# One list of 136 expert blocks with one boundary block for each expert, in place of two lists of 144

**Profiler page.** How to read it: one execution, slowest core, us unless ns; L and a number is a source line. 1 busy time by engine, 2 the same in 40 slices (tenths; PEclk the granted TensorE clock), 3 DMA queues, 4 the chain that set the end, 5 groups by cost and what they waited for, 6 DMA issues and landing times.

```text
span 1543.1 us, 39402 instructions
## 1 busy us (share of the span) xinstructions
PE 1415.8 (92%) x11632; PEld 1263.5 (82%) x11633; DVE 1085.1 (70%) x3497; ACT 938.1 (61%) x1860; POOL 970.0 (63%) x917
## 2 busy tenths in 40 slices
PE   6998999998886999999989998898899999999993
PEld 5888999995554777777777776798899999999993
DVE  6786777776574688778678757766566666668883
ACT  4556878885665666656566555454455555557874
POOL 4777898893341147667677736777755555566661
PEclk9998999999997999999999989999999999999996
DMA  7540000005642002112111102222222222346654
GB/s 276 222 181 1 0 0 0 0 0 207 245 150 58 1 23 92 37 35 98 46 41 35 43 19 85 67 89 83 85 77 82 77 75 79 95 124 223 202 185 177
DMA packets 82831, 139.41 MB, mean 90 GB/s; under 512 B 14446, under 2 KB 59511, under 8 KB 82608
## 3 DMA queue, kind: packets, MB, share of 16 engines
q1 hardware_dynamic: 63024, 95.28, 18.8%
q0 software_dynamic: 17408, 34.65, 6.5%
q10 hardware_dynamic: 2304, 8.39, 1.4%
HBM read 74.03 MB, written 66.32 MB: 91 GB/s over the span
## 4 chain that ended last, share of the span: by engine, by line
PE 69%; DVE 12%; issue 6%; POOL 4%; ACT 4%; DMA 3%; DVEq 1%; ACTq 0%; SPq 0%; POOLq 0%
PE ps L1780 14%; PE ps L1762 11%; PE ps L1556 7%; PE ps L1663 7%; PE ps L1641 6%; PE ps L1565 4%; PE ps L1613 4%; PE ps L1572 4%; PE ps L1535 3%; PE ps L1543 2%; DVE maps L1265 2%; PE ps L1605 2%; POOL routed L788 2%; PE ps L1771 2%; DVE maps L1252 2%
## 5 line engine op out<-in xcount | busy, mean ns | idle before, releaser
L822 POOL DMA_INDIRECT expert_out<-maps x288 | 300.8, 1044 | 180.5 <-DVE maps L1486 114.2
L788 POOL DMA_INDIRECT routed<-maps x256 | 260.5, 1017 | 141.7 <-issue 80.5
L1780 PE MATMUL ps<-x_sb,maps 128*128 x2304 | 281.8, 276 | 7.8 <-ACT maps L999 3.9
L1780 PEld LDWEIGHTS ps<-x_sb,maps 128*128 128x128 f32 x2304 | 268.6, 192 | 9.8 <-issue 9.8
L1762 PE MATMUL ps<-in_parts,w_parts 128*128 128x256 f32 x1728 | 243.3, 291 | 13.9 <-DVE in_parts L1478 13.4
L1762 PEld LDWEIGHTS ps<-in_parts,w_parts 128*128 128x128 f32 x1728 | 216.5, 192 | 18.2 <-DVE in_parts L1478 17.5
L999 ACT ACTIVATE maps<-ps,maps 128x256 f32<-128x256 f32 x576 | 226.5, 483 | 0.8 <-PE ps L1762 0.7
L1641 PE MATMUL ps<-maps 128*128 128x512 f16 x768 | 189.2, 383 | 1.8 <-DVE maps L1260 1.7
L991 ACT CAST in_parts<-ps 128x256 fp32r<-128x256 f32 x144 | 53.5, 372 | 219.8 <-PE ps L1771 219.4
L937 ACT ACTIVATE maps<-ps,small 128x1024 f32<-128x1024 f32 x96 | 106.6, 1111 | 90.6 <-PE ps L1641 90.6
L1556 PE MATMUL ps<-x_sb 128*128 128x128 f32 x1024 | 137.5, 279 | 3.9 <-DVE x_sb L1141 3.8
(11 more groups left out here) (207 smaller groups left out, 2843.7 us busy)
## 6 DMA issues: line engine op xcount, KB each, us to landing
x_sb<-routed SPq DMA_DIRECT2D x144, 136.0 KB
maps<-expert_out SPq DMA_DIRECT2D x16, 1024.0 KB, 6.1
maps<-gate_conv SPq DMA_DIRECT2D x27, 512.0 KB, 3.7
x_sb<-in_x SPq DMA_DIRECT2D x6, 2048.0 KB, 10.3
gate_conv<-maps SPq DMA_DIRECT2D x16, 512.0 KB, 2.7
gate_conv<-x_sb SPq DMA_DIRECT2D x16, 512.0 KB, 2.6
out<-x_sb ACTq DMA_DIRECT2D x16, 512.0 KB, 2.7
expert_out<-maps POOLq DMA_INDIRECT x288
```

Source lines behind the costliest of these rows:

```text
L788: nc.gpsimd.indirect_dma_start(out=routed, out_offset=bass.IndirectOffsetOnAxis(ap=place_u[:, 1 - s, i:i + 1], axis=0), in_=route_rows[:, ...
L822: nc.gpsimd.indirect_dma_start(out=expert_out, out_offset=bass.IndirectOffsetOnAxis(ap=y_to[:, to, a:a + 1], axis=0), in_=y_rows[:, slot, ...
L1780: ins = nc.tensor.matmul(ps[:, 1, (s * SUB + a) * P:(s * SUB + a + 1) * P], hid[:, s, m, a * P:(a + 1) * P], w2[:, ds(e, 1), m * P:(m + 1) ...
```

**Timings so far.**

| | before |
|---|---|
| time, median of 3 runs | 1545.77 us (1541.09 to 1545.95) |
| profiled execution, its own time | 1545.02 us |
| its span | 1543.1 us |
| TensorE busy | 1415.8 us, 92% |
| VectorE busy | 1085.1 us, 70% |
| ScalarE busy | 938.1 us, 61% |
| GpSimd busy | 970.0 us, 63% |
| expert blocks | 144 |

**Computes.**

```python
probs = softmax(xt @ Wr + br)
top_p, top_idx = top_k(probs, 2)                 # 8 experts, 2 for each token
weights = top_p / top_p.sum(-1, keepdims=True)
xe = xn[None] * ln_g[:, None] + ln_b[:, None]    # xn: normalised tokens
h = gelu(einsum('end,edh->enh', xe, W1) + b1)    # D = 128, hidden 512
y = einsum('enh,ehd->end', h, W2) + b2
out = (weights[:, :, None] * y_of_the_two_chosen).sum(1)
```

**Patch.** Full blocks of the first 12 images come first, with no partly filled block among them: at least 96 - 8 = 88 of them are sure, and their table is made early. The other 48 blocks hold what of those is left over, the full and part blocks of all 16 images, and one boundary block for each expert; their table is made when all images are routed. The list has 128 + 8 = 136 blocks. Blocks 24 to 87 run in the rolled loop, 88 to 135 and the two steps behind are unrolled. A merge begins at block 108 and then every 9/4 blocks. The padding behind each region is stored once, ahead of block 88. On VectorE the second addition of a merge stands ahead of the first addition of the next. Cut to its core:

```diff
-PARTS = (12, 4)
-PART_IMAGE = (0, PARTS[0])
-REGION = [n * TOKENS + TOK for n in PARTS]
-FULL_BLOCKS = [n * TOP * TOKENS // TOK for n in PARTS]
-PART_BLOCKS = [-(-(n + EXPERTS - 1) // TURN) * TURN for n in FULL_BLOCKS]
-SPARE = [n - full for n, full in zip(PART_BLOCKS, FULL_BLOCKS)]
-PART_ROWS = [EXPERTS * r + n * TOK for r, n in zip(REGION, SPARE)]
-PART_ROW = (0, PART_ROWS[0])
-PART_BLOCK = (0, PART_BLOCKS[0])
-FFN_BLOCKS = sum(PART_BLOCKS)
+
+
+EARLY = 12
+REGION = IMAGES * TOKENS + TOK
+ALL_FULL = IMAGES * TOP * TOKENS // TOK
+FFN_BLOCKS = ALL_FULL + EXPERTS
+EARLY_FULL = EARLY * TOP * TOKENS // TOK
+EARLY_SURE = EARLY_FULL - EXPERTS
+EARLY_DONE = EARLY_FULL + EXPERTS
+SPARE_ROW = EXPERTS * REGION
+ROWS = SPARE_ROW + EXPERTS * TOK
 MERGE = 3
-MERGE_TURNS = PARTS[0] // MERGE
-MERGE_BLOCK = FFN_BLOCKS - MERGE_TURNS * TURN
-assert PARTS[0] % MERGE == 0 and MERGE_BLOCK == PART_BLOCK[1] + TURN
+MERGE_START = EARLY_DONE + 4
+assert EARLY_SURE % TURN == 0 and EARLY % MERGE == 0
 NOWHERE = 4.0 * COLS
+
+
+def merge_block(n):
+
+    return MERGE_START + n * 9 // 4
+
+
+def merging(i, lag):
+
+    return [n for n in range(EARLY) if isinstance(i, int) and i == merge_block(n) + lag]
...
-    with eng.Fori(0, PART_BLOCK[1] // TURN - first) as k:
+    with eng.Fori(0, EARLY_SURE // TURN - first) as k:
         for r in range(TURN):
-            step(k * TURN + (first * TURN + r), r, lambda q: True, None)
-    for i in range(PART_BLOCK[1], MERGE_BLOCK):
-        step(i, i % TURN, inside, None)
-    with eng.Fori(0, MERGE_TURNS) as k:
-        for r in range(TURN):
-            step(k * TURN + (MERGE_BLOCK + r), r, lambda q: True, k)
-    for i in range(FFN_BLOCKS, FFN_BLOCKS + LAG):
-        step(i, i % TURN, inside, None)
+            step(k * TURN + (first * TURN + r), r, lambda q: True)
+    for i in range(EARLY_SURE, FFN_BLOCKS + LAG):
+        step(i, i % TURN, inside)
 
 
...
-        MERGE_LOAD, MERGE_WEIGH, MERGE_FIRST = (1, 3, 5), (0, 2, 4), (0, 3, 5)
-        MERGE_SECOND, MERGE_TURN = (2, 4, 6), (3, 5, 7)
+        TABLE_STEP = EARLY + 2
+
+        SP_AHEAD = 3
+        MERGE_WEIGH, MERGE_FIRST, MERGE_SECOND, MERGE_TURN = 2, 2, 4, 5
...
-            def complete(g):
-                sp.wait_ge(tables, 2 * g + 2)
+            def early_rows():
+                sp.wait_ge(tables, 1)
+                for k in range(2):
+                    sp.wait_ge(scattered[k], SCATTERS * EARLY // 2)
+
+            def all_rows():
+                sp.wait_ge(tables, 3)
                 for e in range(EXPERTS):
-                    n = sp.value_load(counts_i[g][0:1, e:e + 1], min_val=0, max_val=PARTS[g] * TOKENS)
-                    behind_rows = routed[ds(n + (PART_ROW[g] + e * REGION[g]), TOK), :]
+                    n = sp.value_load(counts_i[0:1, e:e + 1], min_val=0, max_val=IMAGES * TOKENS)
+                    behind_rows = routed[ds(n + e * REGION, TOK), :]
                     sp.dma_start(behind_rows.rearrange("(t p) n -> p t n", p=P),
                                  padding.unsqueeze(1).to_broadcast([P, SUB, ROW])).then_inc(pads_stored, 16)
-                sp.wait_ge(spare_stored, 16 * len(PARTS))
-                sp.wait_ge(pads_stored, 16 * EXPERTS * (g + 1))
+                sp.wait_ge(spare_stored, 16)
+                sp.wait_ge(pads_stored, 16 * EXPERTS)
                 for k in range(2):
-                    sp.wait_ge(scattered[k], SCATTERS * (PART_IMAGE[g] + PARTS[g]) // 2)
-
-
-            def load(i, r, runs, k):
+                    sp.wait_ge(scattered[k], SCATTERS * IMAGES // 2)
+
+
+            def load(i, r, runs):
                 if not runs(i):
                     return
-                if isinstance(i, int) and i in PART_BLOCK:
-                    complete(PART_BLOCK.index(i))
-                row = sp.value_load(step_row_i[0:1, ds(i, 1)], min_val=0, max_val=sum(PART_ROWS) - TOK)
+                if isinstance(i, int) and i == 0:
+                    early_rows()
+                if isinstance(i, int) and i == EARLY_SURE:
+                    all_rows()
+                row = sp.value_load(step_row_i[0:1, ds(i, 1)], min_val=0, max_val=ROWS - TOK)
                 at_least(sp, in_ready, i - RING + 1)
                 sp.dma_start(in_rows[:, r % RING], routed[ds(row, TOK), :].rearrange("(p a) n -> p a n", a=SUB)
                              ).then_inc(in_loaded[r % RING], 16)
-                if k is not None:
-                    merge(k, r)
+                for n in merging(i, SP_AHEAD):
+                    if n == 0:
+                        results_stored(EARLY_DONE)
+                    load_pair(n, n % MERGE)
...
+            def whole_blocks(dst, link):
+                link(nc.vector.tensor_copy(blocks_i, dst))
+                link(nc.vector.tensor_single_scalar(blocks_i, blocks_i, TOK.bit_length() - 1,
+                                                    ALU.logical_shift_right))
+                link(nc.vector.tensor_copy(dst, blocks_i))
+
+            def early_table(e):
                 link = table_link
-                steps = slice(PART_BLOCK[g], PART_BLOCK[g] + PART_BLOCKS[g])
+                steps = slice(0, EARLY_FULL)
                 if e == 0:
                     dve.wait_ge(relu_done, IMAGES)
-                    dve.wait_ge(locate, (PART_IMAGE[g] + PARTS[g]) * LOCATE)
-                    link(nc.vector.tensor_tensor(blocks_f, base[g], region_row[g], ALU.subtract))
-                    nc.vector.tensor_copy(counts_i[g], blocks_f).then_inc(tables, 1)
+                    dve.wait_ge(locate, EARLY * LOCATE)
+                    link(nc.vector.tensor_tensor(full, base, region_row, ALU.subtract))
+                    whole_blocks(full, link)
+                    nc.vector.tensor_scalar(jump, full, -float(TOK), float(REGION), ALU.mult, ALU.add)
+                    nc.vector.memset(step_expert[:, steps], 0.0)
+                    nc.vector.tensor_scalar(step_row[:, steps], step_no[:, steps], float(TOK), None, ALU.mult)
+                    link(nc.vector.tensor_copy(blocks_end[:, 0:1], full[:, 0:1]))
+                else:
+                    link(nc.vector.tensor_tensor(blocks_end[:, e:e + 1], blocks_end[:, e - 1:e], full[:, e:e + 1],
+                                                 ALU.add))
+                if e < EXPERTS - 1:
+                    link(nc.vector.tensor_scalar(step_past[:, steps], step_no[:, steps], blocks_end[:, e:e + 1],
+                                                 None, ALU.is_ge))
+                    nc.vector.tensor_tensor(step_expert[:, steps], step_expert[:, steps], step_past[:, steps], ALU.add)
+                    link(nc.vector.scalar_tensor_tensor(step_row[:, steps], step_past[:, steps], jump[:, e:e + 1],
+                                                        step_row[:, steps], ALU.mult, ALU.add))
+                else:
+                    sure = slice(0, EARLY_SURE)
+                    nc.vector.tensor_copy(step_expert_i[:, sure], step_expert[:, sure])
+                    nc.vector.tensor_copy(step_row_i[:, sure], step_row[:, sure]).then_inc(tables, 1)
+
+            def late_table(e):
+                link = table_link
+                late = slice(EARLY_SURE, FFN_BLOCKS)
+                size = FFN_BLOCKS - EARLY_SURE
+
+                def crossing(first, expert_step, row_step):
+                    link(nc.vector.tensor_scalar(step_past[:, 0:size], late_no, first, None, ALU.is_ge))
+                    if expert_step == 1:
+                        nc.vector.tensor_tensor(late_expert, late_expert, step_past[:, 0:size], ALU.add)
+                    elif expert_step:
+                        nc.vector.scalar_tensor_tensor(late_expert, step_past[:, 0:size], float(expert_step),
+                                                       late_expert, ALU.mult, ALU.add)
+                    link(nc.vector.scalar_tensor_tensor(late_row, step_past[:, 0:size], row_step, late_row,
+                                                        ALU.mult, ALU.add))
+
+                if e == 0:
+                    dve.wait_ge(locate, IMAGES * LOCATE)
+                    link(nc.vector.tensor_tensor(blocks_f, base, region_row, ALU.subtract))
+                    nc.vector.tensor_copy(counts_i, blocks_f).then_inc(tables, 1)
                     link(nc.vector.tensor_scalar(blocks_f, blocks_f, float(TOK - 1), None, ALU.add))
-                    link(nc.vector.tensor_copy(blocks_i, blocks_f))
-                    link(nc.vector.tensor_single_scalar(blocks_i, blocks_i, TOK.bit_length() - 1,
-                                                        ALU.logical_shift_right))
-                    link(nc.vector.tensor_copy(blocks_f, blocks_i))
-                    nc.vector.tensor_scalar(jump, blocks_f, -float(TOK), float(REGION[g]), ALU.mult, ALU.add)
-                    nc.vector.memset(step_expert[:, steps], 0.0)
-                    nc.vector.tensor_scalar(step_row[:, steps], step_no[:, 0:PART_BLOCKS[g]], float(TOK),
```

(166 more changed lines are left out.)

27 lines of the change are left out of this document (21 added, 6 removed).

**After the run.** New time over old: 0.990, so faster.

| | before | after |
|---|---|---|
| time, median | 1545.77 us (1541.09 to 1547.13, 5 runs) | 1528.72 us (1527.07 to 1532.51, 5 runs) |
| ratio, 95% interval | | 0.990 (0.988 to 0.9921) |
| span of the profiled execution | 1543.1 us | 1528.1 us |
| expert blocks | 144 | 136 |

The kernel is 17.0 us faster by the medians; the two profiled spans differ by 15.0 us. In the kernel after, a block's bias addition is L1549 (before: L1486), its projections are L1823 and L1841 (L1762 and L1780), the two additions of a merge L1558 and L1565 (L1495 and L1502).

What follows compares the result with a forecast made beforehand. The prediction took TensorE to bound the kernel from the end of the image loop to the tail. Its terms summed as 1545.8 - 27.4 + 9 + 3 = 1530 us, range 1519 to 1540 us.

Steps and rivals of the forecast that it cites:

- The eight dropped blocks: From the image loop's end to the tail: 8 of 144 blocks go at 3.43 us each, 27.4 us gained.
- First and second additions of two merges that fall into one block: Denser merges: 5.5 us of VectorE work in one block stalls TensorE 1 us in each of nine collisions, 9 us lost.
- The longer late table: Blocks woven into the image loop: VectorE's chain of small linked operations roughly doubles, about 3 us lost.
- Unrolling 50 blocks and one round of padding stores fewer: Unrolling should cost nothing visible; the padding stores ahead of the first block were off the path, their removal worth nothing.
- The way to the other side: Merges: collisions delay two blocks, dense loads slow result stores; twelve merges cost 2.5 us each, 1551 us; slower by over 0.3%: 0.03.

**Why the prediction was right.**

The forecast was 1530 us (1519 to 1540), and 1528.72 us was measured. The main cause of the gain is the eight blocks that are gone, 27.5 us of TensorE's time; denser merges gave back 9.4 us and the longer table 3.7 us. That the sum came within 1.3 us is in part luck, as two of its terms show. Point by point:

**The eight dropped blocks, at the price of a block without merges: right.** The forecast was 8 x 3.43 = 27.4 us. With eight blocks of padding put back behind the last merge, these blocks took 27.5 us in the trace, and the time was 1559.93 us. TensorE bounds this part of the kernel: it is busy for 240 of 240 us between 1100 and 1340 us, before and after, and for 117.66 of 120 us in the merge stretch of the kernel before. So a block that is gone is 3.4 us gone.

**First and second additions of two merges that fall into one block: the mechanism right, the size in part by luck.** The forecast was nine such collisions at 1 us, 9 us; the 1 us was not worked out from a row. The trace has nine waits of TensorE ahead of the down-projection, 11.7 us in all, 1.3 us each. The kernel before had itself waited about 2.4 us in its merge stretch (117.66 of 120 us busy), which the forecast had not taken off. The two errors nearly cancel: from block 107 to the last, the kernel before took 137.4 us for 36 blocks and the kernel after 119.4 us for 28, with twelve merges in both, so 18.0 us were gained where 27.4 were due, 9.4 us lost. The profile's label for these waits is ScalarE's GELU. It is refuted: with seven eighths of ScalarE's weighing left out for these images, its work from 1380 to 1490 us fell from 83.8 to 59.8 us, and the waits stayed (11.6 us, 1529.51 us). With the second addition moved one block on, so that the two additions met in two blocks and not in nine, the waits fell to 3.2 us and the time to 1521.61 us. The means would have hidden it: VectorE was busy for 88.7 of these 110 us.

**The longer late table: the size nearly right, the way there only in part.** The forecast was 3 us from VectorE work spread over the blocks that are woven into the image loop, where this table is made. It was 3.7 us over blocks 14 to 27, and 2.6 to 3.8 us in the traces of the three variants that leave the table's operations as they are, all against the one trace of the kernel before. But it came as lumps and a refund. From block 14 to 23 the new kernel took 47.9 us and the old one 39.5, 8.4 us less, and over the next four blocks the new one got back 4.6 us. Blocks 15 and 16 make 5.1 us of the 8.4. There the first part of the table, 4.9 us of linked operations in a row where there had been 2.1 us, kept TensorE idle for 4.45 us instead of 1.57. Behind that pause the granted clock was 0.57 from 1047 to 1053 us, that is for most of it at the 1.2 GHz level instead of 2.4 GHz, and the twelve matmuls of the up-projection took 2.93 us instead of 1.68. The last part of the table did the same once more on a smaller scale: a pause of 2.85 us, and a granted clock of 0.66 from 1082 to 1087 us. Neither fall of the clock was in the forecast. The refund: in the kernel before, VectorE had waited 12.2 us in these blocks, six times, for GpSimd's result stores, and blocks 21 to 26 followed each other every 5.1 to 5.3 us, which is one round of GpSimd's issues (two scatters and two result stores, 1.3 us from each to the next). In the new kernel none of these waits is left, since VectorE arrives later than the stores. That most of the slack is spent was shown by making each of the table's comparisons three times: a chain longer by some 9 us gave 6.7 us in the trace and 8.5 us by the medians.

**Unrolling 50 blocks and one round of padding stores fewer cost and bring nothing: right as far as was seen.** Blocks 27 to 107, of which 88 to 107 went from a mostly rolled loop into unrolled code, take 275.3 us in both kernels. The padding stores were not tried alone. With eight blocks of padding put back the new list took 1559.93 us, more than the 1544.99 us of the kernel before, so no part of the net gain need be theirs.

**The way to the other side, 30 us for the merges and 3 us for the table: did not come.** They took 9.4 and 3.7 us. VectorE did not stay late for a second block, as the merge stretch shows one wait of TensorE for each collision, and no engine waited there for a result store.

The rest of the difference of 15.0 us between the two spans is 1.0 us gained ahead of block 14 and 0.3 us lost behind the last block. The first is the sum of a block 0 that came 2.4 us earlier and of 1.5 us lost after it, nearly all where the granted clock was 0.72 from 985 to 991 us and 1.00 in the kernel before. It is not explained by the change: block 0 was reached between 975.4 and 980.7 us in the changed kernel and its four variants, whose code up to there differs in one padding store at most. The medians differ by 17.0 us and not 15.0, as the profiled executions (1545.02 and 1529.91 us) lie below the one median and above the other.

**What to carry to other kernels.**

Where one engine is busy without a pause, work taken from it counts in full, and the price is read from the cleanest stretch, not from the one where other work is woven in (3.43 us a block against 3.87 here). Weaving the same side work more densely costs by lumps, not by the mean: write down which pieces of a helper engine meet in one step, and put them into different steps; here moving one addition by a block was worth 7.1 us more by the medians and 9.8 us in the traces. A wait with a surprising name is checked against the timelines of both engines that the instruction waits for before anything is built on it.

**What the runs showed of the hardware that was not expected.**

After a pause of 4.45 us in a stretch where TensorE had been busy for most of the time, the granted clock was 0.57 over the next 6 us, and a group of twelve up-projection matmuls took 2.93 us instead of 1.68, one of sixteen down-projection matmuls 2.76 us instead of 1.95. Step to step that block took 5.66 us (1047.29 to 1052.95); the block behind the shorter pause of the kernel before took 3.85 us, so the clock cost some 1.8 us beside the pause itself. The pauses of up to 1.6 us in the merge stretch left the granted clock at 1.00. Between the two lie a pause of 2.85 us in the same trace, behind which it was 0.66 from 1082 to 1087 us, and one of 2.00 us in the kernel with the lengthened table, behind which the twelve matmuls again took 2.93 us. It also fell once with hardly a pause: it was 0.72 from 985 to 991 us, where the sixteen matmuls of 128 x 8 ahead (1.85 us) were followed by a wait of 0.26 us. The kernel before, with the same sixteen and a wait of 0.22 us, stayed at 1.00; why is open. The Trainium skill, "TensorE: Matmul & The Clock Gate", section "Part 1: The HAM clock gate", says that a gate lets the array run at 1.2 GHz when it has been idle and at 2.4 GHz when it has been busy. The two levels agree with this trace, and so does their order behind the pauses; the fall near 986 us did not come behind an idle array.

A linked operation of VectorE on 128 x 48 numbers, the next one waiting for its semaphore, took 0.23 to 0.27 us in the mean; 7.8 us for 32 of them. On a chain of such operations the count matters more than the size: most of those on 128 x 8 numbers, a sixth of the size, took 0.17 us, with the next starting about 0.2 us after the one before.
